# Eight layers in one kernel: routing one slot sooner, one product for the shared expert, keys before queries

**Profiler page.** The page is one execution under the profiler, slowest core; times in us unless marked ns, Lnnn a source line. Parts: engine busy times, 40 slices in busy tenths (PEclk is TensorE's granted clock), DMA queues, the critical chain, the costliest instruction groups (busy, mean ns, idle before and its releaser), DMA issues. The chain is left out here.

```text
span 1877.9 us, 23760 instructions
## 1 busy us (share of the span) xinstructions
PE 1719.7 (92%) x7374; PEld 936.2 (50%) x7381; DVE 1387.3 (74%) x2189; ACT 906.7 (48%) x2131; POOL 950.4 (51%) x986
## 2 busy tenths in 40 slices
PE   6889988999999899979998999988898988889999
PEld 2346654555555466646665566533243333335665
DVE  5868876555555488856776677579999999997765
ACT  3335544545555355536555433556455464443332
POOL 3833332434333233432121255478989989785555
PEclk9989999999999899979998999989999999899999
DMA  6001110000000011110000133210000000002333
GB/s 246 1 17 52 52 51 12 1 1 1 1 1 1 13 46 48 55 68 1 1 2 1 63 98 103 86 34 1 17 1 13 5 6 12 1 2 81 101 97 108
DMA packets 39995, 70.37 MB, mean 37 GB/s; under 512 B 6400, under 2 KB 13696, under 8 KB 39104
## 3 DMA queue, kind: packets, MB, share of 16 engines
q1 hardware_dynamic: 39872, 68.87, 11.4%
HBM read 64.00 MB, written 1.70 MB: 35 GB/s over the span
## 5 line engine op out<-in xcount | busy, mean ns | idle before, releaser
L2138 POOL TENSOR_TENSOR ssm_hc<-ssm_h,ssm_cm 128x512 f32<-128x512 f32 x256 | 324.2, 1288 | 43.1 <-DVE ssm_h L2192 41.4
L307 PE MATMUL banks<-ffn_x_high,up_high 128*128 128x512 f32 x544 | 291.0, 535 | 8.6 <-DVE ffn_hg L920 3.9
L2077 PE MATMUL banks<-ssm_hc,const 128*128 128x512 f32 x512 | 267.4, 604 | 0.2
L2192 DVE TENSOR_TENSOR_SCAN ssm_h<-banks,ssm_dbx 128x512 f32<-128x512 f32 x208 | 249.7, 1217 | 5.8 <-issue 3.5
L2122 ACT ACTIVATE banks<-banks,a_neg 128x510 f32<-128x510 f32 x256 | 167.1, 659 | 169.3 <-PE banks L2053 167.6
L1804 POOL TENSOR_TENSOR ffn_a<-ffn_p,ffn_wide 128x512 f32<-128x512 f32 x128 | 166.3, 1301 | 142.6 <-PE banks L1736 118.5
L1527 POOL TENSOR_SCALAR wide_pin<-wide_pin,wide_rden 128x256 f32<-128x256 f32 x256 | 117.6, 478 | 221.6 <-DVE wide_rden L1545 221.6
L308 PE MATMUL banks<-ffn_x_low,up_high 128*128 128x512 f32 x544 | 216.9, 399 | 0.0
L309 PE MATMUL banks<-ffn_x_high,up_low 128*128 128x512 f32 x544 | 216.7, 398 | 0.0
L1769 ACT ACTIVATE ffn_th<-banks 128x512 f32<-128x512 f32 (+1 forms) x136 | 80.4, 597 | 181.9 <-PE banks L309 157.4
L1825 DVE SCALAR_TENSOR_TENSOR ffn_p<-ffn_th,banks 128x512 f32<-128x512 f32 (+1 forms) x136 | 93.2, 685 | 99.1 <-ACT ffn_th L1769 57.1
(11 more groups left out here) (218 smaller groups left out, 3414.9 us busy)
## 6 DMA issues: line engine op xcount, KB each, us to landing
ffn_wide<-r_kept SPq DMA_DIRECT2D x256, 128.0 KB, 2.9
ffn_wide<-r_kept SPq DMA_DIRECT2D x64, 256.0 KB, 3.1
ssm_packed<-ssm_parts SPq DMA_DIRECT2D x48, 64.0 KB, 2.0
up_whole<-in_up SPq DMA_DIRECT2D x1, 2304.0 KB, 15.3
weights<-in_weights SPq DMA_DIRECT2D x1, 2048.0 KB, 21.7
up_whole<-in_up SPq DMA_DIRECT2D x1, 2048.0 KB, 8.5
weights<-in_weights SPq DMA_DIRECT2D x1, 1168.0 KB, 23.9
weights<-in_weights SPq DMA_DIRECT2D x1, 1152.0 KB, 8.4
```

Source lines behind the costliest of these rows:

```text
L307: pe.matmul(out, w_high, x_high, start=True, stop=False)
L2077: pe.matmul(k.bank[5][:], k.c("hot")[:, P - row:2 * P - row], hc[:, i % LAG, :], start=False, stop=(i % NP == NP - 1)).then_inc(s["red"], 1)
L2138: pool.tensor_tensor(hc[:, i % LAG, :], h[:, i % HOLD, :], cm[:, i // NP % 2, :], ALU.mult) \
L2192: dve.tensor_tensor_scan(h[:, n % HOLD, :], k.bank[DELTA[n % AHEAD]][:], product, 0.0, ALU.mult, ALU.add).then_inc(s["h"], 1)
```

**Starting point.**

| what | value |
|---|---|
| time, median of 3 | 1880.45 us |
| the profiled execution's own time, and its span | 1880.12 us, 1877.9 us |
| TensorE / VectorE / GpSimd / ScalarE busy over the span | 92 / 74 / 51 / 48% |
| 0 to 120 us (linear attention): TensorE, VectorE busy | 92.64, 83.14 us of 120 |
| 120 to 285 us (first kind, layer 2): TensorE, VectorE busy | 153.77, 134.91 us of 165 |
| 1054 to 1245 us (second kind, layer 6): TensorE, VectorE busy | 183.62, 125.15 us of 191 |
| 1660 to 1870 us (mostly second kind, layer 8): TensorE, VectorE busy | 204.88, 153.74 us of 210 |

**Reference program.**

```python
x = x + L0_attn_a(layernorm(x))   # linear attention   <- touched
x = x + L0_ffn(layernorm(x))      # 8 experts          <- touched
x = x + L0_attn_b(layernorm(x)); x = x + L0_ffn(layernorm(x))   # the second: touched
x = x + L1_attn_a(layernorm(x)); x = x + L1_ffn(layernorm(x))   # the second: touched
x = x + L1_attn_b(layernorm(x)); x = x + L1_ffn(layernorm(x))   # the second: touched

# linear attention, per head
q = elu(q) + 1; k = elu(k) + 1
kv_cumsum = cumsum(einsum('blhd,blhe->blhde', k, v), axis=1); k_cumsum = cumsum(k, axis=1)
out = einsum('blhd,blhde->blhe', q, kv_cumsum) / clip(einsum('blhd,blhd->blh', q, k_cumsum), 1e-6)[..., None]
# first kind
scores = softmax(xt @ gate_w.T); idx = top_k(scores + gate_b, 2)[1]
a = swiglu((xt @ w1 + b1) * (xt @ w3 + b3)); routed = sum of the two experts' (a @ w2 + b2) by their scores
# second kind
shared = (silu(g) * u) @ shared_w_down, where g, u = split(x @ shared_w_gate_up, 2)   # 128 x 128, 64 columns each
```

**Patch.** Four things. In the input stage the turned tokens use banks 5 and 6 in turn, not 0, 1 and 6. In the linear attention the keys' product and features come before the queries'; the first two value products are issued ahead of the block border; the queries' features, the scan of the keys' sum and what follows it stand one slot later from the second pass on; the running state and its weighted copy have rings of 3, not 2; and the guest's pieces are spread over the third and fourth pass. In the first feed-forward kind the routing of passes 2 to 4 (logits, exponential, VectorE's parts) stands one slot sooner, its turn where it was. In the second kind the shared expert's gate and up product are one product of 128 columns, and ScalarE copies the up half from partitions 64 to 127 to a tile on partitions 0 to 63.

```diff
 # turn_in
-    BANKS = (0, 1, 6, 0)
+    BANKS = (5, 6, 5, 6)
...
-                if p == 3:
-                    pe.wait_ge(s["copied"], 1)
+                if p >= 2:
+                    pe.wait_ge(s["copied"], p - 1)
 # linear_attention
+    RING = 3
+    first = lambda p: 1 if p == 0 else 0
+    def value(pe, g):          # moved here from the TensorE program, unchanged
...
+            pe.matmul(k.bank[4][:], w("wk"), k.xn[:, p % 2, :], start=True, stop=True).then_inc(s["k"], 1)
             pe.matmul(k.bank[3][:], w("wq"), k.xn[:, p % 2, :], start=True, stop=True).then_inc(s["q"], 1)
-            pe.matmul(k.bank[4][:], w("wk"), k.xn[:, p % 2, :], start=True, stop=True).then_inc(s["k"], 1)
-        if n == 5:
+        if n == 3 and p == 0:
+            value(pe, 0)
+            value(pe, 1)
+        if n == 6 - first(p):                      # TensorE: the denominator
...
-        if n == 6:
+        if n == 7 - first(p):                      # ScalarE: invert (its keys now before its queries, too)
...
-        if n == 4:
+        if n == 5 - first(p):                      # GpSimd
             pool.wait_ge(s["ksum"], p + 1)
+            pool.wait_ge(s["feat"], 2 * p + 2)
             pool.tensor_tensor(prod[:], ksum[:], q[:], ALU.mult).then_inc(s["prod"], 1)
-        if n == 6:
+        if n == 7 - first(p):
             pool.wait_ge(s["inv"], p + 1)
...
             dve.scalar_tensor_tensor(kk[:, p % 2, :], k.bank[4][:], 0.0, k_low[:], ALU.max, ALU.add) \
                 .then_inc(s["feat"], 1)            # VectorE, n == 3
-        if n == 4:
-            dve.wait_ge(s["feat"], 2 * p + 2)
+            if p == 0:
+                features(dve, p)                   # the queries', moved into a function
+        if n == 5 - first(p):
+            dve.wait_ge(s["feat"], 2 * p + 1)
             dve.tensor_tensor_scan(ksum[:], k.bank[2][:], kk[:, p % 2, :], 0.0, ALU.mult, ALU.add) \
                 .then_inc(s["ksum"], 1)
-        if n == 6:
+        if n == 4 and p >= 1:
+            features(dve, p)
+        if n == 7 - first(p):
             dve.wait_ge(s["den"], p + 1)
...
+    def guest(follow, p, e):
+        if p >= PASSES - 2:
+            follow.slot((p - PASSES + 2) * N + e)
...
-                else:
-                    follow.slot(e)
+                guest(follow, p, e)                # GpSimd, VectorE; TensorE likewise
...
-                if g >= 2:
-                    pool.wait_ge(s["y"], g - 1)
-                pool.tensor_tensor(weighted[:, g % 2, :], state[:, g % 2, :], qn[:, p % 2, :], ALU.mult) \
+                if g >= RING:
+                    pool.wait_ge(s["y"], g - RING + 1)
+                pool.tensor_tensor(weighted[:, g % RING, :], state[:, g % RING, :], qn[:, p % 2, :], ALU.mult) \
...
-                scalar(act, p, 6)
+                if p == PASSES - 1:                # ScalarE
+                    for n in range(N):
+                        guest(follow, p - 1, n)
+                scalar(act, p, 7)
 # biased_ffn (first kind)
-        if n == 4:
+        if n == (4 if p == 0 else 3):
             route_logits(k, pe, s, p, G, E0)
...
-        if n == 5:
+        if n == (5 if p == 0 else 4):
             route_exp(act, s, p, buf)
...
-        for part in {4: (0,), 5: (1,), 6: (2, 3)}.get(n, ()):
+        for part in {4: (0,), 5: (1,), 6: (2, 3)}.get(n if p == 0 else n + 1, ()):
...
-    return Stage(s, home, N, {"lin": (1, 2, 3, 4, 5, 6, 7, 9), ...
+    return Stage(s, home, N, {"lin": (0,) * 5 + (1, 2, 3) + (4, 5, 6, 6, 7, 7, 8, 9), ...
 # capped_ffn (second kind); "sg" and "su" lie side by side as "sgu"
+                if n == 0:
+                    if g >= 3:
+                        pe.wait_ge(s["g_read"], g - 2)
+                    pe.matmul(k.bank[UP[0][g % 3]][:], w("sgu"), k.xn[:, p % 2, :], start=True, stop=True).then_inc(s["g"], 1)
+                    return
                 for m, sem in enumerate("gu"):
...
-                    if n == 0:
-                        ins = pe.matmul(out[0:64, :], w("s" + sem), k.xn[:, p % 2, :], start=True, stop=True)
...
+                if g % N == 0:                     # ScalarE, behind the tanh
+                    if g:
+                        act.wait_ge(s["u_read"], g - N + 1)
+                    act.activation(su[:], k.bank[UP[0][i]][64:P, :], ACT.Copy).then_inc(s["su"], 1)
...
+                other = su[:] if g % N == 0 else k.bank[UP[1][i]][rows, :]     # VectorE
+                dve.tensor_tensor(o[rows], o[rows], other, ALU.mult).then_inc(s["u_read"], 1)
```

More of the change, by code:

```diff
@@ L54, in tables @@
         layout([("wq", P), ("wqf", P), ("wk", P), ("wkf", P), ("wv", P), ("wo", P)]),
-        layout([("gate", E1), ("sg", 64), ("su", 64), ("sd", P)]
+        layout([("gate", E1), ("sgu", P), ("sd", P)]
                + [(f"d{p}", P) for p in range(E1 // 2)]),
@@ L494, in linear_attention @@
     ksum, prod, inv = sb("lin_ksum", [P, T]), sb("lin_prod", [P, T]), sb("lin_inv", [P, T])
+    first = lambda p: 1 if p == 0 else 0
+    def value(pe, g):
+            p, e = g // N, g % N
+            pe.wait_ge(s["n_out"], p + 1)
+            if g >= 2:
+                pe.wait_ge(s["kv"], g - 1)
+            pe.matmul(k.bank[g % 2][:], w(f"wv{e}"), k.xn[:, p % 2, :], start=True, stop=True).then_inc(s["v"], 1)
     def tensor(pe, p, n):
@@ L533, in scalar @@
                 act.wait_ge(s["feat"], 2 * p)
+            act.wait_ge(s["k"], p + 1)
+            link(act.activation(k_low[:], k.bank[4][:], ACT.Relu, scale=-1.0))
+            act.activation(k_low[:], k_low[:], ACT.Exp, scale=-1.0).then_inc(s["k_low"], 1)
             act.wait_ge(s["q"], p + 1)
@@ L536, in scalar @@
             act.activation(q_low[:], q_low[:], ACT.Exp, scale=-1.0).then_inc(s["q_low"], 1)
-            act.wait_ge(s["k"], p + 1)
-            link(act.activation(k_low[:], k.bank[4][:], ACT.Relu, scale=-1.0))
-            act.activation(k_low[:], k_low[:], ACT.Exp, scale=-1.0).then_inc(s["k_low"], 1)
-        if n == 6:
+        if n == 7 - first(p):
             invert(act, p)
@@ L566, in vector @@
                 dve.wait_ge(s["keep"], 1)
[L567 to L570, removed]
             dve.wait_ge(s["k_low"], p + 1)
@@ L582, in vector, with features @@
             dve.tensor_scalar(inv[:], k.bank[5][:], 1e-6, None, ALU.max).then_inc(s["floor"], 1)
+    def features(dve, p):
+        dve.wait_ge(s["q_low"], p + 1)
+        if p >= 1:
+            dve.wait_ge(s["qn"], p)
+        dve.scalar_tensor_tensor(q[:], k.bank[3][:], 0.0, q_low[:], ALU.max, ALU.add).then_inc(s["feat"], 1)
     def run(nxt):
-        kv, state = sb("lin_kv", [P, 2, T]), sb("lin_state", [P, 2, T])
-        weighted = sb("lin_weighted", [P, 2, T])
+        kv, state = sb("lin_kv", [P, 2, T]), sb("lin_state", [P, RING, T])
+        weighted = sb("lin_weighted", [P, RING, T])
         with nc.Block(no_gpsimd_drain=True) as block:
             programs(nxt, block, kv, state, weighted)
+    def guest(follow, p, e):
+        if p >= PASSES - 2:
+            follow.slot((p - PASSES + 2) * N + e)
     def programs(nxt, block, kv, state, weighted):
@@ L604, in ahead @@
                     tensor(pe, p, n)
-                    return
-                if n == 0:
+                if p == PASSES - 1 and n == 5:
                     pe.wait_ge(s["n_ln"], PASSES)
[L608 to L613, removed]
-                if g >= 2:
-                    pe.wait_ge(s["kv"], g - 1)
-                pe.matmul(k.bank[g % 2][:], w(f"wv{e}"), k.xn[:, p % 2, :], start=True, stop=True).then_inc(s["v"], 1)
+                guest(follow, p - 1, n)
             def project(g):
@@ L623, in project @@
                     pe.wait_ge(s["done"], p)
-                pe.matmul(k.bank[6][:], w(f"wo{e}"), weighted[:, g % 2, :], start=(e == 0), stop=(e == N - 1)) \
+                pe.matmul(k.bank[6][:], w(f"wo{e}"), weighted[:, g % RING, :], start=(e == 0), stop=(e == N - 1)) \
                     .then_inc(s["y"], 1)
-            value(0)
-            value(1)
             tensor(pe, 0, 5)
@@ L631, in _ @@
                 if g + 2 < ALL:
-                    value(g + 2)
+                    value(pe, g + 2)
                 ahead(g // N + 1, g % N)
@@ L648, in _ @@
                     act.activation(k.up_high[0][:, cols], k.up_whole[0][:, cols], ACT.Copy).then_inc(s["up_high"], 1)
-                scalar(act, p, 6)
+                if p == PASSES - 1:
+                    for n in range(N):
+                        guest(follow, p - 1, n)
+                scalar(act, p, 7)
             follow.rest()
@@ L688, in _ @@
                 dve.wait_ge(s["kv"], g + 1)
-                if g >= 2:
-                    dve.wait_ge(s["weighted"], g - 1)
-                dve.tensor_tensor_scan(state[:, g % 2, :], k.bank[2][:], kv[:, g % 2, :], 0.0, ALU.mult, ALU.add) \
+                if g >= RING:
+                    dve.wait_ge(s["weighted"], g - RING + 1)
```

(30 more changed lines are left out.)

**Estimate beforehand.** VectorE, often waiting, was taken to pace the linear attention, and a nearly full TensorE both feed-forward kinds. Gains of 7 + 10 + 6.5, and 1 for the clock, made 24.5 us: 1856 us, range 1846 to 1867.

**After the run.** Run time went down by 1.2%.

The kernel after takes 1856.49 us, the median of 4 runs (1854.08 to 1857.87), against 1879.91 us for the kernel before in the same runs: a ratio of 0.9876, 95% interval 0.9864 to 0.9888, 23.4 us. The profiled execution itself took 1857.87 us, its span is 1856.1 us.

What follows compares the result with a forecast made beforehand.

Steps and rivals of the forecast that it cites:

- Linear attention, 7 us forecast: Linear attention stage: VectorE idles and waits less; 7 us for the whole stage, which then ended at 119.2 us.
- head start: Linear attention: values issued before the block border, keys before queries, bring the first weighting 1.5 to 2.5 us forward.
- a deeper ring and an earlier guest: Linear attention: three-deep ring and guest's earlier start take out part of VectorE's later waits; 5 us, an estimate.
- Routing one slot sooner, 10 us forecast: First feed-forward kind: six TensorE waits for routing weights, 13.1 us, go; some return as VectorE waits; 10 us counted.
- the 3 us allowed for: First feed-forward kind: part of the 13.1 us returns as waits for VectorE, busy four fifths of the time; 10 counted.
- One product for the shared expert, 6.5 us forecast: Second feed-forward kind: one product of twice the columns saves 0.86 us in eight passes, 6.9 us; 6.5 counted.
- the 1 us for the clock: Whole kernel: 1 us added to the three stretches' gains for the clock, as a gap costs some clock too.
- Range and chances: Whole kernel: 1846 to 1867 us; chances faster 0.93, within 0.2% 0.04, slower 0.03.
- The rival of the prediction: VectorE, in fixed order, stalls each slot for ScalarE and GpSimd; routing gaps move; about 1886 us; chance of slower 0.03.

**Why the prediction was right in its sum.**

The kernel became 23.4 us faster, where 24.5 was forecast, in the main because the routing in the first feed-forward kind no longer holds up TensorE and because the shared expert's two products became one: done alone, the first made the kernel 10.3 us faster (ratio 0.9945) and the second 8.1 us (0.9957). The third part, the linear attention, brought 1.3 us alone (0.9993, interval 0.9985 to 1.0002). The three make 19.7 us; the 3.7 us to the whole lie within their intervals together. The sum was right while its terms were not; by stages of the two profiled executions, of 21.8 us in all (the medians of the timed runs differ by 23.4):

- **Linear attention, 7 us forecast, 1.3 measured.** This step failed. The forecast was a head start of 1.5 to 2.5 us from issuing the first values ahead of the block border, and 5 us from a deeper ring and an earlier guest (the next stage's preparation, run inside this one). GpSimd's first weighting came at 26.3 instead of 29.8 us, and at the end of the second of four passes the stage was 3.2 us ahead (69.3 for 72.5 us). But the earlier guest, counted as a gain, was a loss: its cut of the tokens stood so early that VectorE waited 4.0 us for ScalarE's half of it (1.5 us before), and everything behind the cut waited too. The third pass took 26.2 us instead of 21.7, and the last gave 2.6 of that back. With the guest in the last pass alone, as in the kernel before, the third pass took 21.2 us and the stage ended at 114.2 us, where it ended at 114.8 to 117.2 in the kernels with the early cut; the time of the whole kernel was the same within its interval (ratio 0.9874 for 0.9876). The other terms were small. With the values issued late again the first pass ended at 48.2 for 48.1 us and the stage at 116.7 us. The second pass took 21.2 us instead of 21.7 in every kernel with the new order and ring. Taking the keys one slot later took 7.4 us off VectorE's waits for them, of which 5.6 came back as other waits, and left the stage's end at 117.1 us. In all VectorE waited 19.9 us in this stage before and 20.3 after. The 1.3 us itself is within the spread of the stage, 116.5 to 118.5 us in kernels that leave it as it was.
- **Routing one slot sooner, 10 us forecast, 8.0 in its two layers.** The mechanism was right: six waits of 2.2 us ahead of the turn, 13.1 us, are gone. The forecast said that some would return as waits for VectorE; 7.1 us did (9.7 to 16.8 us), more than the 3 us allowed for. The two layers gave 2.0 us more than the 6.0 that this leaves; the granted clock there rose from 0.96 and 0.95 to 0.99 and 0.98, which fits and is not proof. Moving TensorE's turn one slot later, with the routing left alone, won 7.5 us in those layers, where the routing moved alone won 7.4, so it was the gap and not the routing's place.
- **One product for the shared expert, 6.5 us forecast, 10.1 in its two layers.** The mechanism was right, the size too small: 0.86 us a pass was counted, 1.10 us measured between the neighbouring down products (2.82 to 1.72 us). With two products of 64 columns side by side in one bank, 0.85 us of it went, the part that was forecast; the other 0.25 us went only with the one product of 128 columns, and why is not shown. It isn't the wait for the second bank: put back ahead of the one product, it changed neither layer (180.4 and 168.0 us with and without). Layer 6 gave another 1.2 us; with the routing's move alone, which doesn't touch it, that layer gave 1.0, so that part may belong to timing and not to the product.
- **Unforeseen, 2.4 us.** The rotary attention, untouched, gave 3.4 us, and the same in every kernel in which the waits ahead of the turn were gone (219.6 to 220.2 us against 223.2 to 223.4); the half clock (1.2 GHz) in its last pass held about 3.4 us in four of these kernels and 13.7 us in two with the waits, worked out from the granted clock in stretches of 4 us. That is the likeliest reason; no run changed the clock alone. The wide attention's layer gave 0.4 us, and the state-space layer took 1.4 us more.

The sum is 1.3 + 8.0 + 10.1 + 2.4 = 21.8 us. Missing are the linear attention's 5.7 us, the routing's 2.0 and the 1 us for the clock, which no stage shows by itself: 8.7 us. The shared expert's 3.6 us and the 2.4 that nobody counted make up 6.0 of them. Range and chances held, but that the timed runs agree with the forecast to half a microsecond is an accident. The rival of the prediction, that a fixed order makes VectorE stall for the other engines and the routing's gaps move, so that the time rises to 1886 us, had part of the mechanism: VectorE did stall at the guest's piece, and 7.1 of the 13.1 us of gaps came back. It was wrong about the price.

What is open: what in layer 3 makes 349.5 or 352 us of the same instructions, and why layer 7 gave 1.2 to 1.4 us back with the one product but not with the two side by side. No kernel tried was measurably faster than the change. Two things are left to try: the turn later together with the shared expert's product, and the guest in the last pass with enough runs to see a difference of 1 to 3 us.

**What to carry to other kernels.**

Count a wait that a change removes as gained only after asking what the waiting engine meets next in its order: on a TensorE that was nearly full, over half of the removed 13 us came back, and on VectorE 7.4 us less waiting for the keys moved no pass's end by more than 0.3 us. Work of the next stage that is put in early must have its input by then: one piece due too soon made its pass 4.5 us longer, of which the next pass gave back 2.6, and used up most of a lead of 3.2 us. A gap in TensorE ahead of one small piece can be closed from either side, by an earlier producer or a later consumer. Errors in a sum cancel, so take a prediction apart by stages even where its total is right, and a stage by passes.

**What the runs showed of the hardware that was not expected.**

Two products of 64 columns each that write different halves of the partitions ran side by side: four half products in 1.08 us, where four into the same partitions of two banks took 1.93 us. The Trainium skill states it, on the page TensorEngine Tiling (Array Packing), section Key Properties: different tiles of the array work independently. The trace agrees, with 0.85 us won a pass. Between the same neighbours one product of 128 columns took 0.25 us less again (1.72 for 1.97 us); what takes the 0.25 us beside products of 64 columns is not shown.

TensorE's clock came back at different times after the same gap: with two small products (0.9 us) ahead of a stage, the first stretch at 1.2 GHz ended some 6 us later and the stage took 3.5 us more, and in the linear attention the same code ended at 114.8 or 117.2 us, with the clock behind one gap granted at 0.97, 0.61 and 1.00 or at 0.83, 0.50 and 0.82 in three stretches of 4 us. A gain of two or three microseconds in one stage of one profile can be the clock's, and here only stages that repeated over several kernels are trusted.
